# Splitting the 106-partition transfers of a graph-network kernel into 96 and 10 partitions

## The chip, the cores and the metric

One core of a Trainium2 chip runs the program. The metric is the device time of one execution in microseconds (us), lower is better; the kernel before has a median of 1355.71 us over 3 runs (1355.2 to 1356.35).

## The reference: what is computed

50000 nodes with 256 features `x`, 12500 edges sorted by receiver `dst`, and 256 features for each edge. The sums of the edges' features by receiver stand beside the node's own features, a three-layer perceptron runs over them, and the result is added to `x` and normalised.

```python
aggr = segment_sum(edge_attr_256, dst, num_segments=50000)
h = relu(concat([x, aggr], -1) @ W1 + b1)     # W1: 512 x 256
h = relu(h @ W2 + b2)                         # 256 x 256
x = layernorm(x + h @ W3 + b3)                # over 256 features
```

## The kernel before

**Steps.** The work is cut into 123 steps of up to 512 rows, held as 128 partitions ("lanes") by 4 rows of 256 floats. Steps 0 to 95 are full node steps (two make a tile of 1024 rows). The nodes left over are 848 rows = 106 lanes by 8 rows: this last tile is steps 96 and 97 (`tail_lanes`, L85). In steps 0 to 97 every node is computed as if it received no edge. Steps 98 to 121 take the 24 full groups of 512 edges, and compute again, with the aggregate, each node that receives an edge in the group; step 122 takes the 212 edges left over, 106 lanes by 2 rows (`edge_lanes`, L92). Their results are scattered over the rows that the node steps stored, so the first scatter has to wait until all stores of the node steps have landed (L538).

**Pipeline.** Every engine runs the same sequence of slots; in slot s TensorE (PE) does layer 1 of step s (L885), transposes the input of step s+1 (L853), then does layer 2 of step s-1 (L885) and layer 3 of step s-2 (L926). In the edge steps it also transposes the gathered aggregate of step s+1, behind the first quarter of layer 3 (L929). ACT and DVE split the operands into a high and a low part (`x_hi`, `x_lo`, `h_hi`, `h_lo`), apply the ReLUs, sum with `x` and bias (L820, L288) and normalise (L633, L789); `y` of step s-3 is complete in slot s. Each engine takes its instructions in order.

**Edge work beside the node steps.** From slot 44 to 92 the groups' edge features are loaded (L336), summed by matrix products and added to `aggr_table` in HBM by indirect transfers that GpSimd (POOL) issues (L513). POOL also fetches `x` of the edges' receivers into `xg` (L500), and SP stores `xg` as `x_edge` in HBM (L384), from where each edge step loads it (L426).

**POOL in the edge steps.** In slot s POOL first gathers the aggregate of step s+2 (L481 writes `aggr_from`, then four transfers of L527), then scatters the outputs of step s-3 (L481 writes `out_at`, then four transfers of L549). Ahead of the scatter it waits for `y` of that step, for the scatter before it and, in slot 101 (step 98), for all stores (L538). `aggr` has two buffers, so the gather of step n waits for PE's aggregate transposes of step n-2 (L524).

**SP's queue.** SP issues all plain transfers, in this order within a slot: the store of `xg` (L384), index rows (L331), edge features (L336), index rows of the edge steps (L410, printed at L331), the load of a node tile three steps ahead (L327, called at L416), the load of an edge step's `x` (L426), and the store of a node tile (L443). Every one waits for its semaphores ahead of the issue, and holds what is queued behind it. The five transfers of 106 lanes are:

- the load of the last node tile, 848 KB, L327, issued in slot 93 (943.60 us);
- the load of the last edge group, 212 KB, L336 (904.22 us);
- the store of its `xg`, 212 KB, L384, in slot 94 (966.07 us);
- the load of `x` for step 122, 212 KB, L426 (1293.1 us);
- the store of the last node tile's `y`, 848 KB, L443, in slot 100 (1037.85 us).

POOL's indirect transfers of 106 lanes and the index loads of the last group (L363, L331) are others. A transfer adds 16 to its semaphore when it has landed; those that wait for it count in 16s (L281, L285, L423, L448, L538, L600, L818, L861, L866).

Of the kernel before, what the change touches and what calls it, by code (L numbers as in the profile page):

```python
# [37 lines left out]
LANES = 128  # L38
SUB = 4
STEP = LANES * SUB  # L40
RING = 4
# [34 lines left out]
def bass_gnn_residual_norm(nc, x, src, dst, edges, w1, b1, w2, b2, w3, b3, out):  # L76
# [31 lines left out]
    def subs(c):  # L108
        return TAIL_SUB if c == STEPS - 1 else SUB

    def act_norms(step):


        return 3 if step.c + 3 <= GROUPS else 2

    def exists(step):
        return 0 <= step.c < STEPS
# [33 lines left out]
    with ctx:  # L151
# [124 lines left out]
        def add_bias3(engine, vector, step):  # L276

            P, J = lanes(step.c), subs(step.c)
            if is_edge_step(step):
                f = step - FIRST_EDGE  # L280
                reached(engine, x_edge_loaded[step.slot(RING)], f.turns(RING, 16, 16))  # L281
            elif step.c == 0:
                engine.wait_ge(x_loaded_first, 16)
            else:
                reached(engine, x_loaded[step.c // 2 % 2], step.turns(4, 16, 16))  # L285

            reached(engine, y_summed, step.count(plus=-RING + 1))
            vector.tensor_tensor(  # L288
                xb3[0:P, step.slot(RING), 0:J, :], xin[0:P, step.c // 2 % 2, step.c % 2, 0:J, :],
                bias3[0:P, :].unsqueeze(1).to_broadcast([P, J, D]), ALU.add  # L290
            ).then_inc(xb3_done, 1)
# [24 lines left out]
        def _(sp):  # L316
            def load_tile(step):

                n = step.turns(2)
                if is_tail(step):  # L320
                    rows = x[PLAIN * STEP:nodes, :].rearrange("(p j) d -> p (j d)", j=2 * SUB)
                    to = xin[0:tail_lanes, step.c // 2 % 2, :, :, :]
                else:
                    rows = x[bass.ds(n * (2 * STEP), 2 * STEP), :].rearrange(
                        "(p j) d -> p (j d)", j=2 * SUB)
                    to = xin[:, step.c // 2 % 2, :, :, :]
                sp.dma_start(to.rearrange("p t j d -> p (t j d)"), rows).then_inc(  # L327
                    x_loaded[step.c // 2 % 2], 16)

            def load_dst_row(to, semaphore, group, n_edges_of):  # L330
                sp.dma_start(to[:, 0:n_edges_of],  # L331
# [1 line left out]
                                 [LANES, n_edges_of])).then_inc(semaphore, 16)  # L333

            def load_edges(group_c, group, n_lanes, n_sub):
                sp.dma_start(e_in[0:n_lanes, group_c % 2, 0:n_sub, :].rearrange("p j d -> p (j d)"),  # L336
                             edges[bass.ds(group * STEP, n_lanes * n_sub), :].rearrange(
                                 "(p j) d -> p (j d)", j=n_sub)).then_inc(e_loaded[group_c % 2], 16)

            def load_weight(name, w):  # L340
                sp.dma_start(raw[name][:, :, :], w.rearrange("(k p) n -> p k n", p=LANES)).then_inc(
# [30 lines left out]
            def slot(s):  # L372
                if s.c < CLEARS:
                    sp.dma_start(table[bass.ds(s.count(CLEAR), CLEAR), :].rearrange(
                        "(p n j) d -> p n (j d)", p=LANES, j=ZERO_SUB),
                        zeros[:, :].unsqueeze(1).to_broadcast([LANES, CLEAR_RUNS, ZERO_SUB * D])
                    ).then_inc(cleared, 16)

                kept = s - 2 - ADD0
                if 0 <= kept.c < PAIRS and (kept.c % 2 == 1 or kept.c == PAIRS - 1):  # L380
                    half = kept.c // 2 % 2
                    P, J = (edge_lanes, TAIL_SUB) if kept.c == PAIRS - 1 else (LANES, SUB)
                    reached(sp, x_fetched[half], kept.turns(4, 16 * SUB, 16 * J))
                    sp.dma_start(x_edge[bass.ds(kept.turns(2) * STEP, P * J), :].rearrange(  # L384
                        "(p j) d -> p (j d)", j=J),
                        xg[0:P, half, 0:J, :].rearrange("p j d -> p (j d)")
                    ).then_inc(x_kept[half], 16)

                g = s + 2
                if g.c <= GROUPS:  # L390
                    reached(sp, own_known, g.count(plus=-3))
                    load_dst_row(dst_row[:, g.slot(RING), :], dst_row_loaded[g.slot(RING)],
                                 g.count(), edge_tail if g.c == GROUPS else STEP)

                ahead = s + 2 - ADD0
                if ahead.c >= 0 and ahead.c % 2 == 0 and ahead.c < PAIRS:
                    gc, group = ahead.c // 2, ahead.turns(2)
                    last = gc == GROUPS

                    reached(sp, sums_done, ahead.count(plus=-2))  # L400
                    load_dst_row(dst_add[:, gc % 2, :], dst_add_loaded[gc % 2], group,
                                 edge_tail if last else STEP)
                    load_edges(gc, group, edge_lanes if last else LANES, TAIL_SUB if last else SUB)

                if is_edge_step(s + 2):
                    f = s + 2 - FIRST_EDGE
                    if f.c == 0:
                        sp.wait_ge(same_done, PAIRS)
                    reached(sp, out_known, f.count(plus=-1))
                    load_dst_row(dst_add[:, f.slot(2), :], dst_out_loaded[f.slot(2)],  # L410
                                 f.count(), edge_tail if f.c == GROUPS else STEP)

                if s.c % 2 == 1 and s.c + 3 <= PLAIN:
                    reached(sp, x_transposed, s.count(plus=1))
                    reached(sp, xb3_done, s.count(plus=1))
                    load_tile(s + 3)  # L416

                if is_edge_step(s + 3):
                    step, f = s + 3, s + 3 - FIRST_EDGE
                    P, J = lanes(step.c), subs(step.c)  # L420
                    if f.c == 0:
                        for n in range(2):
                            sp.wait_ge(x_kept[n], 16 * ((GROUPS + 2 - n) // 2))  # L423
                    reached(sp, x_transposed, step.count(plus=-3))
                    reached(sp, xb3_done, step.count(plus=-3))
                    sp.dma_start(xin[0:P, step.c // 2 % 2, step.c % 2, 0:J, :].rearrange(  # L426
                        "p j d -> p (j d)"),
                        x_edge[bass.ds(f.count(STEP), P * J), :].rearrange(
                            "(p j) d -> p (j d)", j=J)
                    ).then_inc(x_edge_loaded[step.slot(RING)], 16)  # L430

                done = s - 4
                if done.c >= 0 and done.c % 2 == 0 and done.c <= PLAIN:
                    reached(sp, y_done, done.count(plus=2))
                    reached(sp, y_part_done, done.count(plus=2))
                    if is_tail(done):
                        rows = out[PLAIN * STEP:nodes, :].rearrange("(p j) d -> p (j d)", j=2 * SUB)
                        of = y[0:tail_lanes, done.c // 2 % 2, :, :, :]
                    else:
                        rows = out[bass.ds(done.turns(2) * (2 * STEP), 2 * STEP), :].rearrange(  # L440
                            "(p j) d -> p (j d)", j=2 * SUB)
                        of = y[:, done.c // 2 % 2, :, :, :]
                    sp.dma_start(rows, of.rearrange("p t j d -> p (t j d)")).then_inc(  # L443
                        stored[done.c // 2 % 2], 16)

            run_slots(sp, slot)
            for n in range(2):
                sp.wait_ge(stored[n], 16 * ((tiles + 2 - n) // 2))  # L448


        @block.gpsimd
        def _(pool):
# [33 lines left out]
            def slot(s):  # L486
# [46 lines left out]
                if is_edge_step(s - 3):  # L533
                    step, f = s - 3, s - 3 - FIRST_EDGE
                    P, J = lanes(step.c), subs(step.c)
                    if f.c == 0:
                        for n in range(2):
                            pool.wait_ge(stored[n], 16 * ((tiles + 2 - n) // 2))  # L538
                    reached(pool, out_known, f.count(plus=1))
                    list_rows(out_at, out_at_set, out_i, f.count(), f.slot(2), P, J)  # L540
                    if J > act_norms(step):
# [21 lines left out]
        def _(act):  # L563
# [28 lines left out]
            def slot(s):  # L592
# [4 lines left out]
                if now := pair_of(s + 1):  # L597

                    pair, _, P, j0, _ = now
                    reached(act, e_loaded[pair.c // 2 % 2], pair.turns(4, 16, 16))  # L600
                    reached(act, sums_done, pair.count(plus=-1))
                    nc.scalar.copy(e_hi[0:P, pair.slot(2), :, :],
                                   e_in[0:P, pair.c // 2 % 2, j0:j0 + 2, :]).then_inc(e_high, 1)
# [38 lines left out]
        def _(dve):  # L642
# [100 lines left out]
            def slot(s):  # L743
# [63 lines left out]
                if exists(s - 2):  # L807
# [6 lines left out]
                    if step.c - RING >= FIRST_EDGE:  # L814
                        reached(dve, scattered[step.slot(RING)],
                                (step - FIRST_EDGE).turns(RING, 16 * SUB))
                    else:
                        reached(dve, stored[step.c // 2 % 2], step.turns(4, 16))  # L818
                    rows = y[0:P, step.c // 2 % 2, step.c % 2, 0:J, :]
# [26 lines left out]
        def _(pe):  # L846
# [11 lines left out]
            def transpose_x(step):  # L858
                if is_edge_step(step):
                    f = step - FIRST_EDGE  # L860
                    reached(pe, x_edge_loaded[step.slot(RING)], f.turns(RING, 16, 16))  # L861
                    reached(pe, aggr_split, f.count())
                elif step.c == 0:
                    pe.wait_ge(x_loaded_first, 16)
                else:
                    reached(pe, x_loaded[step.c // 2 % 2], step.turns(4, 16, 16))  # L866
                    reached(pe, x_split, step.count())
                    if now := pair_of(step - 2):
                        reached(pe, sums_copied, now[0].count(plus=1))
# [99 lines left out]
```

## Time and profile before

| | us |
|---|---|
| median of 3 runs | 1355.71 |
| lowest, highest | 1355.2, 1356.35 |
| the profiled execution, its whole time | 1357.73 |
| its span, first to last instruction | 1355.9 |
| PE busy in the span | 1288.1 (95%) |
| DVE, ACT, POOL busy | 1197.3 (88%), 944.8 (70%), 503.0 (37%) |
| mean granted TensorE clock | 0.984 of full speed |

Times in the rows are counted from the first instruction of the span. "Idle before" is the time that an engine stood still before an instruction, with what released it. A granted clock of 1.00 is 2.4 GHz and 0.50 is 1.2 GHz; a number between is the mean of a stretch in which both occur. A DMA share is the busy share of 16 DMA engines. Times to landing run from the issue to the semaphore's release; the profile gives none for the 106-lane transfers in its table of issues, so theirs are read from who was released by them.

### The profile page before, as it was taken

What the parts mean: (1) busy time and instruction counts of PE and PEld (TensorE: products, weight loads), DVE (VectorE), ACT (ScalarE), POOL (GpSimd) and SP (SyncE); (2) the same over time, 40 slices, a digit from 0 to 9 for tenths busy, and PEclk for the clock granted to TensorE, in tenths of its full rate; (3) what the DMA queues carried; (4) which work ended last, traced back from release to release, by engine and by line L of the source; (5) the groups of instructions that cost most, each with busy time, mean ns of one, the idle gap of its engine ahead of it and who ended that gap; (6) DMA issues with size and microseconds to landing.
All of it is one profiled execution on the core that took longest, in us unless ns stands there. A gap on an engine that the chain in (4) does not pass through costs nothing.

```text
span 1355.9 us, 25728 instructions
## 1 busy us (share of the span) xinstructions
PE 1288.1 (95%) x7662; PEld 1128.3 (83%) x7662; DVE 1197.3 (88%) x2685; ACT 944.8 (70%) x1627; POOL 503.0 (37%) x504
## 2 busy tenths in 40 slices
PE   6999999999999999999999999999799899999991
PEld 5888778888888888888888888888698788888881
DVE  5999999999998999999999899998688688888882
ACT  5776777777777787877878778877565466665651
POOL 0000000000000345655555555545422567666764
PEclk9999999999999999999999999999899899999996
DMA  9568667677764577787777687776433344444421
GB/s 301 188 245 289 231 240 280 234 266 240 263 244 162 146 222 207 226 228 213 221 224 225 204 229 226 211 208 176 142 120 113 96 134 125 140 146 125 144 83 50
DMA packets 97768, 263.24 MB, mean 194 GB/s; under 512 B 17454, under 2 KB 31656, under 8 KB 85332
## 3 DMA queue, kind: packets, MB, share of 16 engines
q1 hardware_dynamic: 66888, 213.68, 45.6%
q0 software_dynamic: 30816, 48.78, 16.2%
q8 instruction: 32, 0.52, 0.1%
q14 instruction: 32, 0.26, 0.1%
HBM read 122.83 MB, written 142.03 MB: 195 GB/s over the span
## 4 chain that ended last, share of the span: by engine, by line
PE 60%; DVE 12%; issue 11%; DMA 9%; POOL 5%; ACT 1%; DVEq 1%; POOLq 0%; SPq 0%; ACTq 0%
PE z L885 36%; PE z L926 16%; PE xT L853 7%; DMA aggr_table<-sums,add_at 5%; POOL xg L500 3%; DVE h_lo L661 3%; DVE before L685 2%; DVE x_lo L653 2%; DVE y L820 2%; DMA xin<-in_x_dram 2%; PE xT L940 2%; DMA out_dram<-y 2%; DVE stats L825 1%; POOL out_dram L549 1%; POOL aggr_table L513 1%
## 5 line engine op out<-in xcount | busy, mean ns | idle before, releaser
L579 ACT ACTIVATE h_hi<-z,bias 128x512 fp32r<-128x512 f32 (+1 forms) x492 | 338.4, 688 | 182.1 <-PE z L885 174.8
L581 ACT ACTIVATE z<-z,bias 128x512 f32<-128x512 f32 (+1 forms) x492 | 323.3, 657 | 0.0
L661 DVE TENSOR_TENSOR h_lo<-z,h_hi 128x1024 fp32r<-128x1024 f32 (+1 forms) x246 | 297.1, 1208 | 5.2 <-ACT z L581 5.2
L653 DVE TENSOR_TENSOR x_lo<-xT,x_hi 128x1024 fp32r<-128x1024 f32 (+1 forms) x122 | 148.3, 1215 | 81.9 <-ACT x_hi L571 81.7
L926 PE MATMUL z<-hi_w,h_hi 128*128 128x256 f32 (+1 forms) x980 | 199.2, 284 | 2.0 <-DVE y L820 2.0
L926 PE MATMUL z<-lo_w,h_hi 128*128 128x256 f32 (+1 forms) x980 | 196.9, 282 | 0.0
L926 PE MATMUL z<-hi_w,h_lo 128*128 128x256 f32 (+1 forms) x980 | 196.8, 282 | 0.0
L513 POOL DMA_INDIRECT aggr_table<-sums,add_at x98 | 160.3, 1636 | 78.2 <-ACT sums L617 47.7
L825 DVE BATCH_NORM_STATS2 stats<-y 128x6 f32<-128x256 f32 (+1 forms) x490 | 172.2, 414 | 5.9
L481 POOL COPY add_at<-own_i 128x4 int32 (+2 forms) x25 | 4.6, 184 | 461.9 <-DMA aggr_table<-zeros 398.2
L926 PEld LDWEIGHTS z<-hi_w,h_hi 128*128 128x128 f32 (+1 forms) x980 | 159.4, 189 | 12.2 <-issue 2.2
L885 PE MATMUL z<-h_hi,hi_w 128*128 128x512 f32 (+2 forms) x492 | 165.1, 417 | 0.5
L885 PE MATMUL z<-x_hi,hi_w1x 128*128 128x512 f32 (+1 forms) x488 | 155.3, 399 | 10.8 <-DVE h_lo L661 10.8
L633 ACT ACTIVATE y<-y,minus_mean,rstd 128x256 f32<-128x256 f32 (+1 forms) x268 | 145.4, 596 | 25.9 <-DVE minus_mean L771 25.8
L500 POOL DMA_INDIRECT xg<-in_x_dram,x_from x98 | 110.7, 1129 | 123.6 <-ACT sums L617 62.7
L885 PE MATMUL z<-h_hi,lo_w 128*128 128x512 f32 (+2 forms) x492 | 155.0, 397 | 0.0
L885 PE MATMUL z<-h_lo,hi_w 128*128 128x512 f32 (+2 forms) x492 | 154.0, 394 | 0.0
L885 PE MATMUL z<-x_lo,hi_w1x 128*128 128x512 f32 (+1 forms) x488 | 153.2, 395 | 0.0
L885 PE MATMUL z<-x_hi,lo_w1x 128*128 128x512 f32 (+1 forms) x488 | 152.9, 395 | 0.0
L288 DVE TENSOR_TENSOR xb<-xin,bias 128x1024 f32<-128x1024 f32 (+2 forms) x123 | 150.2, 1221 | 0.9 <-issue 0.3
L820 DVE TENSOR_TENSOR y<-z,xb 128x1024 f32<-128x1024 f32 (+2 forms) x123 | 148.9, 1211 | 1.5 <-PE z L926 0.9
L926 PEld LDWEIGHTS z<-hi_w,h_lo 128*128 128x128 f32 (+1 forms) x980 | 150.1, 188 | 0.0
(80 smaller groups left out, 2138.4 us busy)
## 6 DMA issues: line engine op xcount, KB each, us to landing
aggr_table<-zeros SPq DMA_DIRECT2D x40, 1280.0 KB, 9.6
out_dram<-y SPq DMA_DIRECT2D x48, 1024.0 KB
xin<-in_x_dram SPq DMA_DIRECT2D x47, 1024.0 KB, 6.5
dst_add<-in_dst_dram SPq DMA_DIRECT2D x48, 256.0 KB, 5.5
e_in<-in_edge_attr_dram SPq DMA_DIRECT2D x24, 512.0 KB, 7.0
x_edge<-xg SPq DMA_DIRECT2D x24, 512.0 KB, 3.8
xin<-x_edge SPq DMA_DIRECT2D x24, 512.0 KB, 4.8
dst_row<-in_dst_dram SPq DMA_DIRECT2D x24, 256.0 KB, 9.6
```

The lines of the kernel that those rows point to most:

```text
L288: vector.tensor_tensor(xb3[0:P, step.slot(RING), 0:J, :], xin[0:P, step.c // 2 % 2, step.c % 2, 0:J, :], bias3[0:P, :].unsqueeze(1).to_bro ...
L500: nc.gpsimd.indirect_dma_start(out=xg[0:P, half, j, :], out_offset=None, in_=x[:, :], in_offset=bass.IndirectOffsetOnAxis(ap=x_from[0:P, h ...
L513: nc.gpsimd.indirect_dma_start(out=table[:, :], in_=sums[0:P, pair.slot(2), j, :], in_offset=None, out_offset=bass.IndirectOffsetOnAxis(ap ...
L579: nc.scalar.activation(hi[:, step.slot(2), m, 0:N], z[:, m, 0:N], ACT.Relu, bias=bias[:, m:m + 1]).then_inc(high_done, 1)
L581: nc.scalar.activation(z[:, m, 0:N], z[:, m, 0:N], ACT.Relu, bias=bias[:, m:m + 1]).then_inc(relu_done, 1)
L633: last = nc.scalar.activation(rows, rows, ACT.Identity, bias=minus_mean[0:P, j:j + 1], scale=rstd[0:P, j:j + 1])
L653: nc.vector.tensor_tensor(lo[:, :, 0:N], xT[:, :, 0:N], hi[:, :, 0:N].bitcast(FP32), ALU.subtract).then_inc(x_split, 1)
L661: nc.vector.tensor_tensor(lo[:, step.slot(2), :, 0:N], kept[:, :, 0:N], hi[:, step.slot(2), :, 0:N].bitcast(FP32), ALU.subtract).then_inc( ...
L820: nc.vector.tensor_tensor(rows, z3[0:P, 0:J, :], xb3[0:P, step.slot(RING), 0:J, :], ALU.add).then_inc(y_summed, 1)
L825: nc.vector.bn_stats(stats[0:P, j, :], rows[:, j, :]).then_inc(stats_done, 1)
L885: last = nc.tensor.matmul(z[:, m, 0:N], w, v, start=n == 0, stop=n == len(passes) - 1)
L926: last = nc.tensor.matmul(z3[0:P, j, :], v, w, start=n == 0, stop=n == len(passes) - 1)
```

## The change

A new helper cuts a transfer of P lanes at the largest multiple of 16: 128 lanes stay one transfer, 106 lanes become two, of 96 and of 10. It is used for the five transfers listed above and for nothing else. Each part adds 16 to the same semaphore as before, so that every wait on such a semaphore counts 32 where the transfer has two parts. The wait of the first edge steps for a free `y` buffer (DVE, L818) is written as a wait for all stores of that buffer.

```diff
+    def lane_parts(P):
+        whole = P - P % 16
+        return [slice(a, b) for a, b in ((0, whole), (whole, P)) if a < b]
+    def parts_of(c):
+        return len(lane_parts(lanes(c)))
+    def all_stored(n):
+        return 16 * sum(parts_of(2 * t) for t in range(n, tiles + 1, 2))
...
-                reached(engine, x_edge_loaded[step.slot(RING)], f.turns(RING, 16, 16))
+                reached(engine, x_edge_loaded[step.slot(RING)], f.turns(RING, 16, 16 * parts_of(step.c)))
...
-                reached(engine, x_loaded[step.c // 2 % 2], step.turns(4, 16, 16))
+                reached(engine, x_loaded[step.c // 2 % 2], step.turns(4, 16, 16 * parts_of(step.c)))
...
-                sp.dma_start(to.rearrange("p t j d -> p (t j d)"), rows).then_inc(
-                    x_loaded[step.c // 2 % 2], 16)
+                for part in lane_parts(lanes(step.c)):
+                    sp.dma_start(xin[part, step.c // 2 % 2, :, :, :].rearrange(
+                        "p t j d -> p (t j d)"), rows[part, :]).then_inc(
+                            x_loaded[step.c // 2 % 2], 16)
...
+                for part in lane_parts(n_lanes):
+                    sp.dma_start(e_in[part, group_c % 2, 0:n_sub, :].rearrange("p j d -> p (j d)"),
+                                 rows[part, :]).then_inc(e_loaded[group_c % 2], 16)
...
+                    for part in lane_parts(P):
+                        sp.dma_start(rows[part, :], xg[part, half, 0:J, :].rearrange(
+                            "p j d -> p (j d)")).then_inc(x_kept[half], 16)
...
-                            sp.wait_ge(x_kept[n], 16 * ((GROUPS + 2 - n) // 2))
+                            sp.wait_ge(x_kept[n], 16 * sum(
+                                len(lane_parts(edge_lanes if g == GROUPS else LANES))
+                                for g in range(n, GROUPS + 1, 2)))
...
+                    for part in lane_parts(P):
+                        sp.dma_start(xin[part, step.c // 2 % 2, step.c % 2, 0:J, :].rearrange(
+                            "p j d -> p (j d)"), rows[part, :]
+                        ).then_inc(x_edge_loaded[step.slot(RING)], 16)
...
-                    sp.dma_start(rows, of.rearrange("p t j d -> p (t j d)")).then_inc(
-                        stored[done.c // 2 % 2], 16)
+                    for part in lane_parts(lanes(done.c)):
+                        sp.dma_start(rows[part, :], y[part, done.c // 2 % 2, :, :, :].rearrange(
+                            "p t j d -> p (t j d)")).then_inc(stored[done.c // 2 % 2], 16)
...
-                            pool.wait_ge(stored[n], 16 * ((tiles + 2 - n) // 2))
+                            pool.wait_ge(stored[n], all_stored(n))
...
-                    reached(act, e_loaded[pair.c // 2 % 2], pair.turns(4, 16, 16))
+                    reached(act, e_loaded[pair.c // 2 % 2],
+                            pair.turns(4, 16, 16 * len(lane_parts(P))))
...
+                    elif is_edge_step(step):
+                        dve.wait_ge(stored[step.c // 2 % 2], all_stored(step.c // 2 % 2))
                     else:
                         reached(dve, stored[step.c // 2 % 2], step.turns(4, 16))
```

## Rows read from the trace of the kernel before

**Rows 1.** Waits of the whole span: us in total, times, longest.
```profile
POOL out_at L481 <- DMA out_dram<-y: 24.2, 1, 24.2
...
PE xT L853 <- DMA xin<-in_x_dram: 15.0, 2, 9.4
...
PE xT L853 <- DMA aggr<-aggr_table,aggr_from: 6.1, 1, 6.1
```
**Rows 2.** The chain that ended last, around both waits: start, us, what.
```profile
943.60 21.93 DMA xin<-in_x_dram
...
1037.85 21.18 DMA out_dram<-y
```
**Rows 3.** DMA view of 1043 to 1049 us: packets, MB, share of 16 engines.
```profile
q1 hardware_dynamic: 39, 0.32, 12.6%
```
**Rows 4.** L327 (node tiles, 128 lanes), then L426 (edge steps): issue to landing.
```profile
DMA to landing us min/median/max: 4.8/6.5/8.3
...
DMA to landing us min/median/max: 4.7/4.8/7.8
```
**Rows 5.** PE in time, around the first wait: start, us, instruction.
```profile
953.21 0.63 PE L885 MATMUL z<-x_hi,hi_w1x 128*128 128x512 f32 x2
953.68 0.62 PE L885 MATMUL z<-x_hi,lo_w1x 128*128 128x512 f32 x2
...
965.57 1.68 PE L853 MATMUL xT<-identity,xin 106*128 106x106 f32 x8 [9.39 <-DMA xin<-in_x_dram]
...
974.63 0.55 PE L885 MATMUL z<-x_hi,hi_w1x 128*128 128x424 f32 x2
975.02 0.55 PE L885 MATMUL z<-x_hi,lo_w1x 128*128 128x424 f32 x2
...
983.35 0.55 PE L885 MATMUL z<-x_hi,hi_w1x 128*128 128x424 f32 x2
...
985.66 1.04 PE L853 MATMUL xT<-identity,xin 128*128 128x128 f32 x8
```
**Rows 6.** Stretch after the first wait began: busy by engine, clock, DMA share, GB/s.
```profile
962.00:965.00 3.00, 0.00 (x0) 0.00 (x0) 0.00 (x0) 0.00 (x0) 0.00 (x0) 0.50 0.14 48
```
**Rows 7.** PE's aggregate transposes of steps 103 to 106.
```profile
1054.13 1.04 PE L853 MATMUL xT<-identity,aggr 128*128 128x128 f32 x8
1073.42 1.97 PE L853 MATMUL xT<-identity,aggr 128*128 128x128 f32 x8 [6.07 <-DMA aggr<-aggr_table,aggr_from]
1088.25 1.09 PE L853 MATMUL xT<-identity,aggr 128*128 128x128 f32 x8
1101.36 1.03 PE L853 MATMUL xT<-identity,aggr 128*128 128x128 f32 x8
```
**Rows 8.** SP's issues in slots 94 and 95.
```profile
966.07 0.26 SPq L384 DMA_DIRECT2D x_edge<-xg  x1
...
972.12 0.36 SPq L426 DMA_DIRECT2D xin<-x_edge  x1
```
**Rows 9.** POOL's last fetch and first scatter copy; ACT's `y` of step 98.
```profile
951.68 1.59 POOL L500 DMA_INDIRECT xg<-in_x_dram,x_from  x1 [0.30 <-issue]
...
1059.21 0.18 POOL L481 COPY out_at<-out_i 128x4 int32<-128x4 int32 x1 [24.20 <-DMA out_dram<-y]
...
1043.10 1.09 ACT L633 ACTIVATE y<-y,minus_mean,rstd 128x256 f32<-128x256 f32 x2
```
**Rows 10.** Gathers of L527, 106-lane ones among them, 1290 us on: issue to landing.
```profile
DMA to landing us min/median/max: 5.0/5.6/6.1
```
**Rows 11.** The end: POOL's scatter of step 119 and what released it.
```profile
1320.91 0.99 POOL L549 DMA_INDIRECT out_dram<-y,out_at  x1 [3.25 <-ACT y L633]
```
**Rows 12.** POOL: one slot of the edge steps, and a scatter of another.
```profile
1200.29 0.19 POOL L481 COPY out_at<-out_i 128x4 int32 x1
...
1213.99 0.20 POOL L481 COPY out_at<-out_i 128x4 int32 x1
...
1292.81 1.86 POOL L549 DMA_INDIRECT out_dram<-y,out_at  x1 [1.11 <-issue]
```

More of the change, by code:

```diff
@@ L321, in load_tile @@
                     rows = x[PLAIN * STEP:nodes, :].rearrange("(p j) d -> p (j d)", j=2 * SUB)
-                    to = xin[0:tail_lanes, step.c // 2 % 2, :, :, :]
                 else:
@@ L325, in load_tile @@
                         "(p j) d -> p (j d)", j=2 * SUB)
-                    to = xin[:, step.c // 2 % 2, :, :, :]
-                sp.dma_start(to.rearrange("p t j d -> p (t j d)"), rows).then_inc(
-                    x_loaded[step.c // 2 % 2], 16)
+                for part in lane_parts(lanes(step.c)):
+                    sp.dma_start(xin[part, step.c // 2 % 2, :, :, :].rearrange(
+                        "p t j d -> p (t j d)"), rows[part, :]).then_inc(
+                            x_loaded[step.c // 2 % 2], 16)
             def load_dst_row(to, semaphore, group, n_edges_of):
@@ L335, in load_edges @@
             def load_edges(group_c, group, n_lanes, n_sub):
-                sp.dma_start(e_in[0:n_lanes, group_c % 2, 0:n_sub, :].rearrange("p j d -> p (j d)"),
-                             edges[bass.ds(group * STEP, n_lanes * n_sub), :].rearrange(
-                                 "(p j) d -> p (j d)", j=n_sub)).then_inc(e_loaded[group_c % 2], 16)
+                rows = edges[bass.ds(group * STEP, n_lanes * n_sub), :].rearrange(
+                    "(p j) d -> p (j d)", j=n_sub)
+                for part in lane_parts(n_lanes):
+                    sp.dma_start(e_in[part, group_c % 2, 0:n_sub, :].rearrange("p j d -> p (j d)"),
+                                 rows[part, :]).then_inc(e_loaded[group_c % 2], 16)
             def load_weight(name, w):
@@ L383, in slot @@
                     reached(sp, x_fetched[half], kept.turns(4, 16 * SUB, 16 * J))
[L384 to L387, printed above, removed]
+                    rows = x_edge[bass.ds(kept.turns(2) * STEP, P * J), :].rearrange(
+                        "(p j) d -> p (j d)", j=J)
+                    for part in lane_parts(P):
+                        sp.dma_start(rows[part, :], xg[part, half, 0:J, :].rearrange(
+                            "p j d -> p (j d)")).then_inc(x_kept[half], 16)
                 g = s + 2
@@ L422, in slot @@
                         for n in range(2):
-                            sp.wait_ge(x_kept[n], 16 * ((GROUPS + 2 - n) // 2))
+                            sp.wait_ge(x_kept[n], 16 * sum(
+                                len(lane_parts(edge_lanes if g == GROUPS else LANES))
+                                for g in range(n, GROUPS + 1, 2)))
                     reached(sp, x_transposed, step.count(plus=-3))
                     reached(sp, xb3_done, step.count(plus=-3))
[L426 to L430, printed above, removed]
+                    rows = x_edge[bass.ds(f.count(STEP), P * J), :].rearrange(
+                        "(p j) d -> p (j d)", j=J)
+                    for part in lane_parts(P):
+                        sp.dma_start(xin[part, step.c // 2 % 2, step.c % 2, 0:J, :].rearrange(
+                            "p j d -> p (j d)"), rows[part, :]
+                        ).then_inc(x_edge_loaded[step.slot(RING)], 16)
                 done = s - 4
@@ L437, in slot @@
                         rows = out[PLAIN * STEP:nodes, :].rearrange("(p j) d -> p (j d)", j=2 * SUB)
-                        of = y[0:tail_lanes, done.c // 2 % 2, :, :, :]
                     else:
@@ L441, in slot @@
                             "(p j) d -> p (j d)", j=2 * SUB)
-                        of = y[:, done.c // 2 % 2, :, :, :]
-                    sp.dma_start(rows, of.rearrange("p t j d -> p (t j d)")).then_inc(
-                        stored[done.c // 2 % 2], 16)
+                    for part in lane_parts(lanes(done.c)):
+                        sp.dma_start(rows[part, :], y[part, done.c // 2 % 2, :, :, :].rearrange(
+                            "p t j d -> p (t j d)")).then_inc(stored[done.c // 2 % 2], 16)
             run_slots(sp, slot)
             for n in range(2):
-                sp.wait_ge(stored[n], 16 * ((tiles + 2 - n) // 2))
+                sp.wait_ge(stored[n], all_stored(n))
         @block.gpsimd
@@ L860, in transpose_x @@
                     f = step - FIRST_EDGE
-                    reached(pe, x_edge_loaded[step.slot(RING)], f.turns(RING, 16, 16))
+                    reached(pe, x_edge_loaded[step.slot(RING)], f.turns(RING, 16, 16 * parts_of(step.c)))
                     reached(pe, aggr_split, f.count())
@@ L865, in transpose_x @@
                 else:
-                    reached(pe, x_loaded[step.c // 2 % 2], step.turns(4, 16, 16))
+                    reached(pe, x_loaded[step.c // 2 % 2], step.turns(4, 16, 16 * parts_of(step.c)))
                     reached(pe, x_split, step.count())
```

## The prediction, made blind

> **What bounds the kernel now.** I read the waits of the whole span first, then the chain that ended last, then PE's own order of time around the two places that they name. TensorE is busy 1288.1 of 1355.9 us, so time can only come from where PE stands still or runs at a lower clock. Away from the start and the end, two of its waits have size: 9.4 us for the load of a node tile and 6.1 us for a gathered aggregate [rows 1]. The chain shows that both have a transfer of 106 lanes behind them: it runs 21.93 us through the load of the last node tile, and later 21.18 us through the store of the last tile [rows 2]. POOL stands 24.2 us ahead of its first scatter because of that store [rows 1], and the gather for step 104 is queued behind this scatter.
>
> Why they are slow shows in a stretch in which only the tail store moves: 12.6% of 16 engines busy, 0.32 MB in 6 us [rows 3]. 12.6% of 16 is two engines, at 27 KB per us each, while 14 stand idle. A full tile of 128 lanes, with more bytes, lands in 4.8 to 8.3 us [rows 4].
>
> **The two stalls priced.** Stall 1: layer 1 of step 95 starts at 953.21, of step 96 at 974.63, 21.42 us apart; the next slot takes 983.35 - 974.63 = 8.72 us [rows 5]. Step 95 is 512 columns wide and step 96 424, so pairs of its matmuls start 0.47 instead of 0.39 us apart [rows 5]; six pairs make 0.48, so that the slot would be 9.20 us without the wait. Stall 1 costs 21.42 - 9.20 = 12.2 us: 9.39 of idling and 2.8 after it, because the granted clock falls to 0.50, which is 1.2 GHz, while PE idles [rows 6].
>
> Stall 2: the aggregate transposes are 19.29 and 14.83 us apart where the next distance is 13.11 [rows 7]. 34.12 - 26.22 = 7.9 us, 6.07 of idling and the rest the lower clock again.
>
> **What the change does to them.** The unknown is how long 848 KB take as 96 and 10 lanes; no row has such shapes. Lower end: 4.8 us, the fastest full tile. Upper end: 21.9 us, as now, and 0.4 for the second issue on SP. I take 6.5 us, the median of full tiles of 1024 KB on all engines [rows 4], because 90% of the bytes are in a part of nearly that shape; the 10 lanes hold 80 KB, and even one engine at the 27 KB per us of rows 3 moves them in 3 us beside it.
>
> A page has a price for the split. The Trainium skill (DMA: Bandwidth & Descriptors, on why a DMA increments its semaphore by 16) says that a transfer uses the largest number of engines, up to 16, that divides its slowest dimension; that gives 106 lanes two, as rows 3 show, 96 sixteen and 10 ten. By it the load would land as I take it, and no row here shows the last two counts.
>
> The load is issued at 943.60 [rows 2], and PE is ready for it at 965.57 - 9.39 = 956.18 [rows 5]. It has 12.6 us, so anything from 4.8 to 12 us removes stall 1 whole: 12.2 us.
>
> The store is issued at 1037.85 [rows 2]. From POOL's first scatter copy at 1059.21 to the aggregate transpose of step 104 at 1073.42 are 14.2 us [rows 7, 9], and PE was ready at 1073.42 - 6.07 = 1067.35. So POOL must begin by 1053.1, which leaves the store 15.3 us. With 6.5 us and 0.4 for its second part it lands at 1044.8. What is late next on POOL is `y` of step 98, ready at 1043.10 + 1.09 = 1044.2 [rows 9]; POOL itself is free from 1059.21 - 24.20 = 1035.0 [rows 9]. It begins about 1044.8, 8.3 us before the limit, and stall 2 goes whole: 7.9 us.
>
> The other three transfers (edge features, `xg` store, `x` for step 122) are worth nothing directly: no wait of PE names them, and each is issued over ten us ahead of its use, the `xg` store apart, which comes below. Without that cover each could cost what is left of its landing. The extra issues are five of about 0.35 us [rows 8], 1.8 us on SP. Behind the tail load on SP stands only a wait for `xg`, behind the tail store nothing in its slot. The rewritten wait of DVE is for the same tile as before, and nobody waits longer; counts of 32 for 16 cost nothing where both parts have landed.
>
> **What moves up against what does not.** After stall 1 PE wants everything 12.2 us earlier, but the start of the edge steps hangs on POOL's last fetches, which do not move with PE. SP stands behind them until 966.07, stores `xg`, waits for that to land, and reloads `x` for step 98 at 972.12 [rows 8]. PE transposes it at 985.66 now [rows 5], at 973.5 then. If the fetches still came at 966, the reload would land at 972.12 + 7.8 = 979.9 [rows 4, 8], too late. But the last fetch was issued at 951.68 [rows 9], and gathers, 106-lane ones among them, land in 5.0 to 6.1 us [rows 10], so 957.8; that it came at 966, half a us behind the tail load, I put down to the load that filled the two engines. Then the `xg` store goes at 957.8, at worst in its old 972.12 - 966.07 = 6.05 us plus 0.4, and the reload at 964.3 lands by 972.1, 1.4 us early; with the median of 4.8 it is 4.4 early.
>
> At the end, POOL's scatter of step 119 waits 3.25 us for ACT's `y` [rows 11], so the compute chain and not POOL sets it, and the end moves with PE.
>
> **Sum.** 12.2 + 7.9 = 20.1 us. The profiled span of 1355.9 becomes 1335.8, its execution of 1357.73 us 1337.6. That execution is 2.0 us over the median; from the median 1355.71 the forecast is **1335.6 us**.
>
> **The rivals.**
> *The first edge step is late* (0.12). The last fetches stay at 966 by themselves; then the reload of step 98 makes PE wait 979.9 - 973.5 = 6.4 us, with some 1.8 of lower clock as in stall 2, and the time is 1335.6 + 8.2 = 1343.8. For it: the reload has only 1.4 us to spare by the slow ends. Against: the fetch came just when the load did.
>
> *The parts share the same engines* (0.05). If a transfer of fewer than 128 lanes goes to two engines anyway, 106 lanes take their 21.9 us and the second issue: 1355.7 to 1356.5, no change. The rows have no 96-lane transfer to refute it; against it, two engines for 106 looks like division, 106 being 2 x 53. The Trainium skill (DMA: Bandwidth & Descriptors, rules for kernel authors) speaks for no gain: two transfers to disjoint partition halves share the same engines and serialise, and one should be used. That would give this rival's time; rows 3, with 14 engines idle, show that the premise does not hold for the transfer that is split here.
>
> *POOL becomes the bound, and it is slower* (0.03). POOL begins 14.4 us earlier in its cycle, beside other DVE work. A scatter that takes 0.99 us [rows 11] takes 1.86 in some slots [rows 12]; if all eight transfers of a slot did, the slot would grow by 7 us. POOL's longest slot that I saw is 13.70 us against PE's 13.11 [rows 7, 12]. PE has 8.3 us in hand and 18 slots follow, so this eats the whole gain from a mean of 13.11 + (20.1 + 8.3) / 18 = 14.7 us, and at 14.9 it gives about 1359.5. Against: no slot comes near.
>
> **How the numbers follow.** The forecast has 0.80. Its own spread is small: the stalls are read to half a us, the runs spread 1.2 us, and full hiding holds over the whole range of landing times of full tiles; 1332.5 to 1338. The range 1332.5 to 1342 adds the milder half of the first rival, where the reload is a few us late; the rest is left out. Under 0.2% (2.7 us) a measurement of this kernel tells no change. Faster is the forecast and the first rival, 0.92; same is the second rival, 0.05; slower 0.03.
>
> **What would show it.** Right: PE's waits for the tile load and the aggregate both gone, clock at 1.00 from 940 to the end of the edge steps, layer 1 of step 96 some 9.2 us behind step 95, tail load and store landed within 9 us with all engines busy, POOL's wait for the store of a few us ended by ACT's `y` or the store. Wrong: a DMA share of an eighth still behind the tail load; a new PE wait for `x` of step 98; POOL slots over 14 us; or an end that does not move with PE.

## The result, and the profile after

The changed kernel has a median of 1337.1 us (1334.25 to 1337.95, 4 runs) against 1355.61 of the kernel before (4 runs): ratio 0.9859, 95% interval 0.9844 to 0.9875, 18.5 us faster. The forecast was 1335.6 us, range 1332.5 to 1342.

The profiled span fell from 1355.9 to 1335.4 us. The lines of the page and the waits of the whole span that answer to [rows 1] (us in total, times, longest):

```profile
span 1335.4 us, 25733 instructions
...
PE 1284.5 (96%) x7662; PEld 1125.9 (84%) x7662; DVE 1199.4 (90%) x2685; ACT 944.4 (71%) x1627; POOL 507.3 (38%) x504
...
PEclk9999999999999999999999999999999999999996
```

```profile
POOL out_at L498 <- DMA out_dram<-y: 10.2, 1, 10.2
...
PE xT L873 <- DMA xin<-in_x_dram: 6.0, 1, 6.0
```

PE's wait for the tail load has gone; the one of 6.0 us that is left is the first load of the kernel, which was in the total of 15.0 before. PE's wait for the aggregate is not in the list any more, and the clock stands at 9 (90% of full speed or more) until the end. PE in time around the former first wait, which answers to [rows 5], and the aggregate transposes of steps 103 to 105 that answer to [rows 7]:

```profile
953.02 0.63 PE L905 MATMUL z<-x_hi,hi_w1x 128*128 128x512 f32 x2
...
962.24 0.55 PE L905 MATMUL z<-x_hi,hi_w1x 128*128 128x424 f32 x2
...
1041.71 1.04 PE L873 MATMUL xT<-identity,aggr 128*128 128x128 f32 x8
1054.76 1.03 PE L873 MATMUL xT<-identity,aggr 128*128 128x128 f32 x8
1067.78 1.03 PE L873 MATMUL xT<-identity,aggr 128*128 128x128 f32 x8
```

The slot of step 95 takes 9.22 us where it took 21.42, so 12.2 us went there. The two distances between transposes add to 26.07 where they were 34.12, so 8.05 went there. Together 20.25 us. SP issued the tail load at 942.18 us, and from 949 to 958 us its queue of plain transfers moves nothing, so the load's rows had moved within 6.8 us of the issue.

The tail store on the move, 1025 us on. First two stretches with busy time by engine, clock, DMA share and GB/s, then SP's two issues and POOL's first scatter copy:

```profile
1027.00:1029.00 2.00, 2.00 (x14) 1.78 (x14) 2.00 (x3) 1.90 (x4) 0.00 (x0) 1.00 0.80 234
1029.00:1031.00 2.00, 2.00 (x20) 2.00 (x19) 1.16 (x6) 1.66 (x3) 0.00 (x0) 1.00 1.04 430
```

```profile
1025.40 0.79 SPq L460 DMA_DIRECT2D out_dram<-y  x2
...
1032.74 0.18 POOL L498 COPY out_at<-out_i 128x4 int32<-128x4 int32 x1 [10.15 <-DMA out_dram<-y]
```

Where an eighth of the engines was busy [rows 3], all are now; the load of an edge step's `x`, issued at 1024.92, moves beside the store. POOL goes on 7.3 us after the store's issue instead of 21.

### The profile page after: what moved, and what is told of

Its sections match the earlier page's. It is cut to its first block, busy times and chain, and to the rows that moved or that the text cites. A ratio compares the mean times of both kernels' runs of the same rounds, so it can differ in the third digit from the quotient of the medians.

```text
span 1335.4 us, 25733 instructions
## 1 busy us (share of the span) xinstructions
PE 1284.5 (96%) x7662; PEld 1125.9 (84%) x7662; DVE 1199.4 (90%) x2685; ACT 944.4 (71%) x1627; POOL 507.3 (38%) x504
## 4 chain that ended last, share of the span: by engine, by line
PE 68%; DVE 12%; issue 10%; DMA 4%; POOL 3%; ACT 1%; DVEq 1%; POOLq 0%; ACTq 0%
PE z L905 41%; PE z L946 18%; PE xT L873 7%; DMA aggr_table<-sums,add_at 4%; DVE before L703 2%; DVE h_lo L679 2%; DVE x_lo L671 2%; PE xT L960 2%; POOL xg L517 2%; DVE y L840 2%; DVE stats L845 1%; POOL out_dram L566 1%; DMA out_dram<-y,out_at 1%; DVE mean_var L854 0%; ACT h_hi L596 0%
## 5 line engine op out<-in xcount | busy, mean ns | idle before, releaser
L946 PEld LDWEIGHTS z<-hi_w,h_hi 128*128 128x128 f32 (+1 forms) x980 | 159.4, 189 | 12.2 <-issue 2.2
L946 PEld LDWEIGHTS z<-lo_w,h_hi 128*128 128x128 f32 (+1 forms) x980 | 149.8, 188 | 0.0
```

The source lines that it names most:

```text
L946: last = nc.tensor.matmul(z3[0:P, j, :], v, w, start=n == 0, stop=n == len(passes) - 1)
```

## The experiments

The medians of the kernel before in the three batches of experiments were 1357.45, 1355.75 and 1357.26 us and, in the batch of the changed kernel, 1355.61, so that times across batches are compared to about 2 us, and the traces to less. For the traces a mark helps: the last sum of edge features (step 92) stands ahead of every transfer of 848 KB, and from there to the end of the span it is 1355.9 - 933.82 = 422.1 us before and 1335.4 - 933.63 = 401.8 after, a difference of 20.3. In the four traces without a stall and without blocks of 64 lanes (the change, the two large ones, 104 and 2 lanes, even and odd lanes) the stretch is 401.8 to 401.9 us.

In all of them the helper looks up the lane at which each of the five transfers is cut; 106 means whole, and the entry `scatter` is not used. The label of the run stands behind a line where one fence shows two runs.

**One large transfer at a time.**

```diff
+    CUT = {'load': 96, 'edges': 106, 'keep': 106, 'reload': 106, 'store': 106, 'scatter': 106}   # load_only
+    CUT = {'load': 106, 'edges': 106, 'keep': 106, 'reload': 106, 'store': 96, 'scatter': 106}   # store_only
```

> Only the load of the last node tile is cut into 96 and 10 lanes, the other four transfers stay whole. My theory: stall 1 goes and stall 2 stays as it was, 1355.6 - 12.2 = 1343.4 us (1342.4 to 1344.5); PE still waits some 6 us for the aggregate of step 104, behind a store of about 21 us. Rival (the two stalls are one cost that shows up elsewhere when one is taken away): under 3 us of gain, 1352.6 or more.

> Only the store of the last node tile is cut into 96 and 10 lanes. My theory: stall 2 goes and stall 1 stays, 1355.6 - 7.9 = 1347.7 us (1346.7 to 1348.8); PE still waits 9.4 us for the tail load. Rival (the gain is all in the load): 1355 us.

Load alone: 1346.13 us, ratio 0.9920 (0.9903 to 0.9936), 11.3 us faster. Store alone: 1348.73, ratio 0.9941 (0.9924 to 0.9957), 8.7 us faster. The load alone lies outside the range written down for it, 1342.4 to 1344.5, which was counted from 1355.6; the kernel before took 1357.45 in this batch. The waits keep what was not touched:

```profile
POOL out_at L500 <- DMA out_dram<-y: 24.6, 1, 24.6
...
PE xT L875 <- DMA aggr<-aggr_table,aggr_from: 6.4, 1, 6.4
```

```profile
PE xT L875 <- DMA xin<-in_x_dram: 15.0, 2, 9.2
...
POOL out_at L500 <- DMA out_dram<-y: 10.3, 1, 10.3
```

The first pair is the load alone, the second the store alone. The two gains add to 20.0 us; from the mark to the end the two runs take 411.0 and 412.6 us, 11.1 and 9.5 less than before. The stalls are two separate costs, and none comes up elsewhere.

That the single gains are not 12.2 and 7.9 lies in the stall that each run keeps. Its wait is nearly the same, but the lower clock behind it is not. From PE's transposes of step 96, which end stall 1, to those of step 97 it is 8.71 us in the changed kernel (955.82 to 964.53), 11.36 before (965.57 [rows 5] to the first line here) and 10.15 with the store alone (the other two):

```profile
976.93 0.89 PE L853 MATMUL xT<-identity,xin 106*128 106x106 f32 x8
```

```profile
963.07 1.67 PE L875 MATMUL xT<-identity,xin 106*128 106x106 f32 x8 [9.21 <-DMA xin<-in_x_dram]
...
973.22 0.89 PE L875 MATMUL xT<-identity,xin 106*128 106x106 f32 x8
```

Before, the granted clock is still 0.50 from 969 to 971 us; with the store alone it is 1.00 from 966.5 us on. Why it came back sooner there stays open. So the price of a stall differs by a us or so from run to run.

**The two large ones, the three small ones.**

```diff
+    CUT = {'load': 96, 'edges': 106, 'keep': 106, 'reload': 106, 'store': 96, 'scatter': 106}   # two_big
+    CUT = {'load': 106, 'edges': 96, 'keep': 96, 'reload': 96, 'store': 106, 'scatter': 106}   # three_small
```

> The two transfers of 848 KB are cut into 96 and 10 lanes, the three of 212 KB stay whole. My theory: the small ones are worth nothing; the store of xg takes some 1 to 3 us longer than in the changed kernel, the reload of step 98 goes out at about 965 and lands by 971, 2 us ahead of PE, so the time is that of the changed kernel, 1337.1 us (1336 to 1338.5). Rival (the store of xg decides when the edge steps start): PE waits for x of step 98, 1340 us or more.

> Only the three transfers of 212 KB (edge features, store of xg, x of step 122) are cut into 96 and 10 lanes, the two of 848 KB stay whole. My theory: worth nothing, the time of the kernel before within 1.5 us, both stalls stay. Rival (they carry part of the gain, since the load alone and the store alone were measured at 11.3 and 8.7 us): 2 us or more faster.

The two large ones alone: 1336.55 us, ratio 0.9844 (0.9828 to 0.9861), as the whole change, and 401.8 us from the mark to the end, too. The three small ones: 1353.65 us, ratio 0.9985 (0.9976 to 0.9995), which is 2.1 us faster: outside the 1.5 us of the theory, and just the 2 us of the rival. PE's two stalls are in its trace, a little shorter:

```profile
PE xT L875 <- DMA xin<-in_x_dram: 14.0, 2, 8.5
...
PE xT L875 <- DMA aggr<-aggr_table,aggr_from: 5.8, 1, 5.8
```

The profiled spans differ by more, 1355.9 - 1350.5 = 5.4 us, but 3.6 of that lie ahead of the mark. Most of those 3.6 cannot be the split: a layer-1 pair early in the kernel (before, then this run) is already 2.6 us ahead, 866 us before the first changed transfer.

```profile
37.80 0.63 PE L885 MATMUL z<-x_hi,hi_w1x 128*128 128x512 f32 x2
```

```profile
35.24 0.63 PE L907 MATMUL z<-x_hi,hi_w1x 128*128 128x512 f32 x2
```

The profiled runs differ by up to 3.1 us at this point (35.24 to 38.37). From the mark on the small ones are 1.8 us ahead, and half of that shows in the traces. SP issues the tail load 8.59 us behind the mark (930.17 in this run) instead of 9.78, and PE's first wait ends 30.87 us behind it instead of 31.75:

```profile
938.76 0.28 SPq L340 DMA_DIRECT2D xin<-in_x_dram  x1
```

The other runs that cut the small ones issue it 8.55 to 8.92 us behind the mark (but for the blocks of 64 lanes, 12.90), those that leave them whole 9.46 to 10.01. So with the small ones cut the first stall ends some 0.9 us sooner; the other 0.9 us is no more than the lower clock behind a stall differs by, and is not shown to be theirs. Where no stall is left, the small ones are worth nothing.

**Where the cut lies.**

```diff
+    CUT = {'load': 53, 'edges': 106, 'keep': 106, 'reload': 106, 'store': 53, 'scatter': 106}   # halves53
+    CUT = {'load': 104, 'edges': 106, 'keep': 106, 'reload': 106, 'store': 104, 'scatter': 106}   # cut104
```

> The two transfers of 848 KB are cut into 53 and 53 lanes, the small ones stay whole. My theory (what counts is the number of engines by which the lanes can be divided): 53 is a prime number, so each part gets one engine; at 27 KB per us 424 KB take 15.7 us, and if both parts get the same engine 31.4 us: the load lands 10 us later than before and the store too, about 1376 us. If they get different engines, 16.5 us each: PE waits 4 us for the load and 1 us for the aggregate, 1342 us. Rival (two transfers side by side are what helps, wherever they are cut): 1337 us.

> As the run with the two large transfers alone, but cut at 104 and 2 lanes. My theory: 104 lanes divide over 13 engines, 832 KB at 13 x 27 KB per us take 2.4 us and a fixed part, the 2 lanes go beside; both land well before their limits of 12.6 and 15.3 us, so the time is the same as with 96 and 10, 1336.5 us (1335.5 to 1338). Rival (it must be all 16 engines): 1340 us or more.

Two halves of 53 lanes: 1389.95 us, ratio 1.0241 (1.0220 to 1.0262), 32.5 us slower than before. The DMA view of 970 to 976 us (SP's queue, then POOL's) and two of PE's transposes:

```profile
q1 hardware_dynamic: 19, 0.16, 6.2%
q0 software_dynamic: 19, 0.00, 0.2%
```

```profile
981.09 1.67 PE L875 MATMUL xT<-identity,xin 106*128 106x106 f32 x8 [26.32 <-DMA xin<-in_x_dram]
...
1092.10 1.97 PE L875 MATMUL xT<-identity,xin 128*128 128x128 f32 x8 [13.57 <-DMA xin<-x_edge]
```

6.2% of 16 engines is one engine: both parts sit on the same one, at 26 KB per us. The load lands some 38 us after its issue at 942.38. That is worse than the 1376 us expected: the first stall grew by 17 us and not by 10, and a third one came that was not foreseen, an ordinary load of `x` that SP issued behind the tail store and that took 4.37 us to issue and landed about with it. DVE stood 16.1 us behind the same store, so that load was not all that held the kernel there. The rival, by which two transfers side by side help wherever they are cut, is out. The Trainium skill (DMA: Bandwidth & Descriptors, on why a DMA increments its semaphore by 16) has it so: 53 has no divisor up to 16 but 1, and a transfer that SP issues takes the lowest-numbered engines. This trace agrees, with its sixteenth; which engine it is, no row shows.

Cut at 104 and 2: 1337.5 us, ratio 0.9862 (0.9845 to 0.9878), as with 96 and 10. From 949 to 952 us, while the tail load moves, its queue has a share of 77.3%, near 13 engines of 16 (81%); in the changed kernel it is 101.2% from 946 to 947. The transfers need to land within their limits and no more; all sixteen engines are not needed.

**What a split costs where it isn't needed.**

```diff
     def lane_parts(of, P):
+        whole = CUT[of] if P < LANES else (64 if of == "store" else LANES)   # stores64
...
+        if of == "store" and P == LANES:                                     # stores_odd
+            return [slice(0, P, 2), slice(1, P, 2)]
```

> As the changed kernel, and all 48 stores of full node tiles are cut too, into 64 and 64 lanes. My theory: both halves already use all engines, so nothing is gained, and 48 more issues of some 0.35 us lie in SP's waits: 1337.1 us within 1.5. Rival (a split costs a fixed part of each transfer that shows): 48 x some 0.3 us, 1350 us.

> As the run with all full stores cut into 64 and 64 lanes (1367.3 us), but one part takes the even lanes and the other the odd ones, so that each engine moves rows from as wide a range of partitions as in the whole transfer. Theory A (a block of 64 neighbouring lanes uses only part of the ways into SBUF, and that makes the halves slow): time back at 1337 us within 2, and the hardware queue's share between 100 and 400 us back from 83.5% to about 73%. Theory B (twice as many transfers and packets cost it, wherever they are cut): 1367 us and 83% again.

Blocks of 64 lanes: 1367.26 us, ratio 1.0077 (1.0060 to 1.0094), some 30 us slower than the changed kernel, more than either theory foresaw. Even and odd lanes: 1337.21 us, ratio 0.9856 (0.9840 to 0.9872), no cost at all. Three traces in the same stretches (busy time by engine, clock, DMA share, GB/s): the changed kernel, blocks of 64, even and odd lanes.

```profile
60.00:400.00 340.00, 329.86 (x1925) 284.12 (x1923) 326.23 (x788) 253.41 (x434) 0.00 (x0) 1.00 0.73 256
440.00:900.00 460.00, 459.50 (x2824) 407.59 (x2823) 435.12 (x913) 357.98 (x639) 248.70 (x217) 1.00 0.75 215
```

```profile
60.00:400.00 340.00, 329.81 (x1922) 283.95 (x1921) 326.40 (x786) 253.37 (x435) 0.00 (x0) 1.00 0.83 254
440.00:900.00 460.00, 445.20 (x2672) 385.66 (x2671) 409.99 (x861) 334.39 (x599) 223.43 (x203) 1.00 0.76 202
```

```profile
60.00:400.00 340.00, 329.80 (x1923) 283.89 (x1922) 326.35 (x787) 253.19 (x434) 0.00 (x0) 1.00 0.73 256
440.00:900.00 460.00, 459.95 (x2827) 407.93 (x2826) 434.93 (x913) 358.42 (x639) 249.59 (x217) 1.00 0.74 215
```

With blocks the engines are busy 0.83 of the time for the bytes that took 0.73. While only node steps run, PE does not feel it. From 440 us on, where the edge features are summed beside them, it does: 445.20 us busy instead of 459.50, and at the mark (963.28 us) the run is 29.7 us behind. ACT's wait for the adds to `aggr_table` grows, in these lines of the whole span (changed kernel, then blocks):

```profile
ACT sums L635 <- DMA aggr_table<-sums,add_at: 23.9, 10, 3.8
```

```profile
ACT sums L637 <- DMA aggr_table<-sums,add_at: 135.1, 45, 4.1
```

So it is not the number of transfers or SP's issues, which are the same 96 in both, but which lanes a part holds. That ACT's wait is how it reaches PE is read from these lines and not tested by itself. Nor do the runs tell on which side of the transfer it arises, since with even and odd lanes the rows in HBM alternate too. The Trainium skill (DMA: Bandwidth & Descriptors, the descriptor swizzle) says that in a transfer of 128 lanes, engines 0 to 7 write one half of the ports of the on-chip memory (lanes 0 to 63), and engines 8 to 15 the other; a block of 64 lanes would then stay on half of them. It speaks of writes, and these stores read; the two runs agree with it, but no row shows a port.

**A version that beats both.** POOL's last scatter has 106 lanes too, at the very end. Here it goes out with 128; the row numbers of the last 22 lie past the end and are dropped by the bounds check.

```diff
+                    P = LANES
                     list_rows(out_at, out_at_set, out_i, f.count(), f.slot(2), P, J)
...
-            dve.wait_ge(spare_known, 2)
+            nc.vector.memset(out_i[:, GROUPS * SUB:CHUNKS], 2 * nodes).then_inc(spare_known, 1)
+            dve.wait_ge(spare_known, 3)
```

> As the changed kernel, and POOL's last scatter (step 122, 106 lanes) goes out with 128 lanes, whose last 22 have row numbers past the end of the output and are dropped. My theory: 106 lanes sit on few engines here too, and at the very end nothing hides it: the gap ahead of the scatter shrinks from 4.1 to 2.2 us, two issues from 1.59 to 0.99, the landing from some 5 to 2.4 us; about 5 us together, 1332 us (1330 to 1334). Rival (the last landing is set by the receipt of the last rows, whatever the lanes): 1336 us.

1330.54 us, ratio 0.9816 (0.9799 to 0.9832). POOL at the end, first the changed kernel, whose span ends at 1335.4, then this one, which ends at 1326.9:

```profile
1323.97 1.59 POOL L566 DMA_INDIRECT out_dram<-y,out_at  x1 [4.10 <-issue]
1325.87 1.58 POOL L566 DMA_INDIRECT out_dram<-y,out_at  x1 [0.30 <-issue]
```

```profile
1319.19 0.98 POOL L567 DMA_INDIRECT out_dram<-y,out_at  x1 [2.06 <-DMA out_dram<-y,out_at]
1321.60 0.98 POOL L567 DMA_INDIRECT out_dram<-y,out_at  x1 [1.44 <-issue]
```

From the end of the last instruction to the end of the span it is 4.3 us instead of 8.0, and from the mark on the kernel is 5.8 us shorter than the changed one, where about 5 were expected. The landing gave more than that, and the second issue gave some back: it came 1.44 us behind the first instead of 0.30.

That 106 lanes sit on few engines here too shows in the DMA views. In the kernel before, whose last scatter is the same, POOL's queue still moves at two sixteenths from 1350 to 1352 us, 2 us behind the last issue (1346.35 + 1.58 us); here the rows of the second issue have all moved in some 0.35 us (the stretch from 1322 to 1324 in 40 slices, busy tenths):

```profile
q0 software_dynamic: 52, 0.06, 12.7%
```

```profile
DMA  0000000000000000000000099694400000000000
```

## Why the prediction was right

- *The two stalls priced*: 12.2 and 7.9 us forecast, 12.2 and 8.05 in the trace. Forecast and trace rest on the same run of the kernel before, so this shows that both stalls went whole and that nothing else moved; it does not show that every run loses as much. The load alone and the store alone gave 11.3 and 8.7 in the medians, and the lower clock behind a stall differed by over a us between runs, which the forecast did not reckon with.
- *6.5 us for a split transfer*: the store took 7.3, and the load's rows had moved within 6.8. The size did not matter below the limits of 12.6 and 15.3 us, as the run with 104 and 2 lanes shows again. POOL's wait for the store, named as "a few us" among the signs, is 1044.8 - 1035.0 = 9.8 us by the prediction's own times, and 10.15 in the trace.
- *The other three worth nothing*: the run without them is as fast as the change. That they are worth 2.1 us where both stalls are left was not foreseen.
- *What moves up against what does not*: the last fetch was to land at 957.8 and SP's store of `xg` went out at 958.03. That this fits so closely is luck: the fetch was issued at 950.95 instead of 951.68 and took 7.1 us, over the 5.0 to 6.1 of the forecast. The reload went at 962.87 and PE took `x` of step 98 at 973.26 without a wait. That the fetch hung on the tail load and not on itself is borne out by the halves of 53, where that store went out at 978.75 us, 2 us ahead of the load's landing at 981, and by the packets of both queues, shown in the last section.
- *The rivals*: the late first edge step and the slow POOL did not come. That both parts sit on the same few engines is what happens at 53 and 53; at 96 and 10 all engines are busy.
- *The sum*: 20.1 us forecast, 20.3 in the traces from the mark on, 18.5 in the medians. The rest lies in the runs: the medians with the two large ones alone, with 104 and 2 lanes, and with even and odd lanes differ from those before by 20.9, 18.3 and 20.1. The spread of the start, 3.1 us among profiled runs, was not in my account, which had 1.2 for the runs of the kernel before.

## What to carry to other kernels

Look for transfers whose lane count has no large divisor up to 16, as 106 (two engines here) and 53 (one): a DMA share of one or two sixteenths behind a wait gives them away. Cut them so that the large part divides well, and ask only that it lands before its wait. Leave transfers that already use all engines whole, above all do not cut them into blocks of neighbouring lanes, and count the lanes of indirect ones too, first of all at the end, where nothing hides them.

## What was not expected

Blocks of 64 neighbouring lanes are dear: 0.83 instead of 0.73 of engine time for the same work, and 30 us where adds to memory go on beside the stores. And one clogged engine holds up transfers that have nothing to do with it: with the halves of 53, an issue on SP took 4.37 us, and POOL waited 26.20 us for its adds, though hardly a packet of an indirect transfer moved after 962 (20 packets from 962 to 968):

```profile
981.47 0.18 POOL L500 COPY aggr_from<-dst_i 128x4 int32<-128x4 int32 x1 [26.20 <-DMA aggr_table<-sums,add_at]
```

The counts tell why so few packets take so long: POOL's queue moves one small packet for each 8 KB packet of the tail load, 20 and 20 from 962 to 968, 19 and 19 from 970 to 976, as an engine would that takes the two queues in turn. The kernel before has the same from 963 to 964 us:

```profile
q1 hardware_dynamic: 7, 0.06, 13.6%
q0 software_dynamic: 7, 0.00, 0.4%
```

From 965 to 966 us, when the tail load is through, 136 packets of POOL's queue move, and SP's store of `xg` goes out at 966.07. This is the delay that the prediction put down to the load that filled the two engines.
